# A merged four-sample transformer kernel: generation on VectorE in independent neighbours, chains in single steps, head weights on GpSimd, another merge table

## The diff under test

In the generation, each VectorE operation used to wait for the one just ahead of it; now the operations are reordered (with more temporaries), and each waits only for its own operands. The base chain becomes six steps instead of two, and each round's angles, rotations and products become finer steps. The chains of the norms (`ln_stats`, `ln_aggr`), of the routing weights, of the text head weights (`topw`, `topz`, `topn`, `topv`), of `s4_out` and of the quantisation become single steps as well, which the merge can place apart. Adding epsilon in the norms moves from VectorE to GpSimd. The sum of the four weighted heads moves from VectorE to GpSimd for 14 of the 16 text tiles: one product over 128x308, one addition over 128x154 and one over 128x77, in place of four VectorE operations over 128x77. ORDER is a new table.

```diff
-    out = [("kgen_base", 0, 0), ("kgen_base", 0, 1)]
+    out = [("kgen_base", 0, n) for n in range(6)]
     for dh in range(ND + 1):
         if dh < ND:
-            out += [("kgen_ang", 0, dh), ("kgen_rot", 0, dh), ("kgen_sin", 0, dh)]
+            out += [("kgen_ang", 0, dh), ("kgen_rnd", 0, dh), ("kgen_rot", 0, dh), ("kgen_sin", 0, dh)]
         if dh >= 1:
-            out += [("kgen_mul", 0, dh - 1), ("kgen_mm", 0, dh - 1)]
+            out += [("kgen_mul", 0, dh - 1), ("kgen_tab", 0, dh - 1), ("kgen_amp", 0, dh - 1), ("kgen_mm", 0, dh - 1)]
...
-            out.append(("topw", b, t))
+            out += [("topw", b, t), ("topz", b, t), ("topn", b, t), ("topv", b, t)]
...
+    return [("idft", b, h), ("s4_out", b, h), ("s4_add", b, h), ("ln_stats", b, ffn), ("ln_aggr", b, ffn),
             ("ln_apply", b, ffn), ("norm_T", b, ffn), ("ffn_up", b, h), ("ffn_down", b, h),
-            ("ln_stats", b, out), ("ln_apply", b, out), ("ln_stats", b, quant), ("ln_apply", b, quant),
-            ("quant", b, h), ("quant_T", b, h), ("quant_mm", b, h)]
+            ("ln_stats", b, out), ("ln_aggr", b, out), ("ln_apply", b, out), ("ln_stats", b, quant), ("ln_aggr", b, quant),
+            ("ln_apply", b, quant), ("quant_max", b, h), ("quant_sc", b, h), ("quant_inv", b, h), ("quant", b, h), ("quant_int", b, h),
+            ("quant_T", b, h), ("quant_mm", b, h)]
...
-S H2 M W5 S W3 H W K F4 H2 K H3 F M H3 K6 H K2 H K H5 K2 H9 K8 H5 W4 K H W E2 H E2 H K E2 H E2 H E K E K H2 E4 C E2
-K E3 H E H E3 C H3 E3 K E2 C K E6 C H2 E C E H E4 H E2 C E3 H E4 H E C E10 H3 C H E6 C H C H5 E2 U2 H E H E C E H2
...
-E C E2 C E O T2 E3 T E O E2 O T C2 U5 T7 O T2 O T O T6 W2 T Z W2 Z T2 O Z2 O W7 Z O4 Z3 O2 Z2 O Z O2 W O Z2 O Z2 O
-Z2 O W Z O Z W
+H S H M H S K5 W2 F2 H3 F3 K H2 K2 M K H5 K4 H K2 W6 H5 K4 H3 K2 H4 K2 H2 K7 H2 K H3 K W2 K W4 H2 K2 E2 K H3 E2 K H2 E
+H2 E4 K H E4 K3 E5 H2 K C2 E2 H2 E2 H3 K C K H E12 C E H C E3 H E2 C E H E3 H E5 H C E8 H E C U4 H3 C E3 U H2 T H E3 H
...
+T2 E O E5 T3 C T E7 O2 T2 C T O2 E3 U E9 C E4 O2 T3 C E2 C2 O U4 T5 U T6 U T2 O T O T O T4 O T4 W T3 Z4 W2 T2 O Z5 O
+W4 Z O3 W O3 Z4 O Z2 O Z O3 Z O3 Z3 W3 O2 Z2 O Z W O3 W Z6 W O Z O Z
 """
...
-            def gelem(name, ins):
+            def made(name, ins):
                 ins.then_inc(g_dve, 1)
-                dve.wait_ge(g_dve, GD[name])
...
-                    dve.wait_ge(ln_st[k], n)
+                if kind == "ln_aggr":
+                    k = norm_of(i)
+                    dve.wait_ge(ln_st[k], turn(b, i))
                     for t in tiles_of(b, i):
                         ins = dve.bn_aggr(mv[k][:, t, :], st[k][:, t, :])
                     ins.then_inc(ln_mv[k], 1)
-                    dve.wait_ge(ln_mv[k], n)
-                    dve.tensor_scalar(ve[k][:, r], mv[k][:, r, 1], EPS, None, ALU.add).then_inc(ln_ve[k], 1)
...
+                        elif n >= 2:
+                            dve.wait_ge(top_w, 4 * (plain_until(n - 2) + 1))
...
+                if kind == "topz":
+                    n = b * T + i
                     dve.wait_ge(top_sel, n + 1)
-                    dve.tensor_reduce(TZ[:, a, 0, :], TE[:, a], AX, ALU.add).then_inc(top_z, 1)
+                    dve.tensor_reduce(TZ[:, n % 2, 0, :], TE[:, n % 2], AX, ALU.add).then_inc(top_z, 1)
+                if kind == "topn":
+                    n = b * T + i
                     dve.wait_ge(top_z, n + 1)
-                    dve.reciprocal(TZ[:, a, 1, :], TZ[:, a, 0, :]).then_inc(top_zi, 1)
+                    dve.reciprocal(TZ[:, n % 2, 1, :], TZ[:, n % 2, 0, :]).then_inc(top_zi, 1)
+                if kind == "topv" and summed(b, i):
+                    n = b * T + i
+                    a = n % 2
                     dve.wait_ge(top_zi, n + 1)
-
-                    if n == 0:
-                        dve.wait_ge(tm_ready, 1)
-                    dve.tensor_scalar(TZ[:, a, 2, :], TZ[:, a, 1, :], TM[:, n:n + 1], 1.0 / H1, ALU.mult, ALU.mult)\
-                       .then_inc(top_w, 1)
-                    if summed(b, i):
-                        continue
-                    dve.wait_ge(top_w, n + 1)
-                    if n >= 2:
-                        k, m = FILL[("am_T", (n - 2) // T, (n - 2) % T, 0)]
-                        dve.wait_ge(side_full[k], m + 1)
-                    for h in range(H1):
-                        if h == 0:
-                            dve.tensor_scalar(AM[:, a, 0:NK], TE[:, a, h, :], TZ[:, a, 2, h:h + 1], None, ALU.mult)\
-                               .then_inc(top_acc, 1)
-                        else:
-                            dve.wait_ge(top_acc, plain_until(n) * H1 + h)
-                            dve.scalar_tensor_tensor(AM[:, a, 0:NK], TE[:, a, h, :], TZ[:, a, 2, h:h + 1], AM[:, a, 0:NK],
-                                                     ALU.mult, ALU.add).then_inc(top_acc, 1)
+                    dve.tensor_scalar(TZ[:, a, 2, :], TZ[:, a, 1, :], TM[:, n:n + 1], None, ALU.mult)\
+                       .then_inc(top_v, 1)
...
+                if kind == "quant_max":
+                    n = turn(b, i)
+                    dve.wait_ge(ln_out["quant"], n)
+                    dve.tensor_reduce(qa[:, 0, part(b, i)], xnorm["quant"][:, part(b, i)], AX, ALU.max, apply_absolute_value=True)\
+                       .then_inc(q_amax, 1)
+                if kind == "quant_sc":
+                    r = part(b, i)
+                    dve.wait_ge(q_amax, turn(b, i))
+                    dve.tensor_scalar(qa[:, 1, r], qa[:, 0, r], 1e-12, 1.0 / QMAX, ALU.max, ALU.mult).then_inc(q_scale, 1)
...
-                    gelem("d1", dve.tensor_tensor(g["t1"], gc("are"), gc("are"), ALU.mult))
-                    gelem("d2", dve.tensor_tensor(g["t2"], gc("aim"), gc("aim"), ALU.mult))
-                    gelem("d3", dve.tensor_tensor(g["t3"], g["t1"], g["t2"], ALU.add))
-                    gelem("dd", dve.reciprocal(g["dd"], g["t3"]))
+                    made("a32", dve.tensor_scalar(g["a32"], g["ar"], float(CC), None, ALU.mult))
+                    dve.wait_ge(g_dve, GD["uk"])
+                    made("r", dve.tensor_tensor(g["r"], g["un"], g["uk"], ALU.subtract))
+                    made("d3", dve.tensor_tensor(g["t3"], g["t1"], g["t2"], ALU.add))
+                    dve.wait_ge(g_dve, GD["r"])
+                    made("u32a", dve.tensor_scalar(g["t4"], g["r"], float(CC), None, ALU.mult))
+                    dve.wait_ge(g_dve, GD["d3"])
+                    made("dd", dve.reciprocal(g["dd"], g["t3"]))
...
-                    gelem(("y0", i), dve.tensor_tensor(G1a[:], u32, av, ALU.mult))
-
-                    dve.tensor_scalar(G1b[:], G1a[:], cc("cosoff"), ROUND, ALU.add, ALU.add).then_inc(g_dve, 1)
-                    gelem(("y1", i), dve.tensor_scalar(G1c[:], G1a[:], cc("sinoff"), ROUND, ALU.add, ALU.add))
-                    dve.scalar_tensor_tensor(G1b[:], G1b[:], ROUND, G1a[:], ALU.subtract, ALU.subtract).then_inc(g_dve, 1)
-                    gelem(("y", i), dve.scalar_tensor_tensor(G1c[:], G1c[:], ROUND, G1a[:], ALU.subtract, ALU.subtract))
+                if kind == "kgen_rnd":
+                    if i >= 2:
+                        dve.wait_ge(g_dve, GD["t4", i - 2])
+                    dve.wait_ge(g_dve, GD["y0", i])
+                    made(("x1", i), dve.tensor_scalar(G1b2[i % 2][:], G1a[:], cc("cosoff"), ROUND, ALU.add, ALU.add))
+                    made(("y1", i), dve.tensor_scalar(G1c2[i % 2][:], G1a[:], cc("sinoff"), ROUND, ALU.add, ALU.add))
+                    dve.wait_ge(g_dve, GD["e0", i])
+                    made(("e1", i), dve.tensor_scalar(G2b2[i % 2][:], G2a[:], cc("cosoff"), ROUND, ALU.add, ALU.add))
...
+                if kind == "kgen_tab":
                     G1b, G1c, G2b = G1b2[i % 2], G1c2[i % 2], G2b2[i % 2]
-                    p1 = ga["p1"][:, DH * i:DH * (i + 1)].unsqueeze(2).broadcast_to((P, DH, CA))
-                    p2 = ga["p2"][:, DH * i:DH * (i + 1)].unsqueeze(2).broadcast_to((P, DH, CA))
-                    dve.wait_ge(g_act, GA["s2", i])
-                    gelem(("t1", i), dve.tensor_tensor(G1b[:], G1b[:], p1, ALU.mult))
-                    gelem(("t2", i), dve.tensor_tensor(G1c[:], G1c[:], p2, ALU.mult))
-                    gelem(("t3", i), dve.tensor_tensor(G1b[:], G1b[:], G1c[:], ALU.add))
                     dve.wait_ge(g_act, GA["e2", i])
-                    gelem(("t4", i), dve.tensor_tensor(G1d[:], G1d[:], G1b[:], ALU.mult))
-                    gelem(("tab", i), dve.tensor_tensor(G2c[:], G2c[:], G2b[:], ALU.mult))
+                    made(("tab", i), dve.tensor_tensor(G2c[:], G2c[:], G2b[:], ALU.mult))
+                    dve.wait_ge(g_dve, GD["t2", i])
+                    made(("t3", i), dve.tensor_tensor(G1b[:], G1b[:], G1c[:], ALU.add))
+                if kind == "kgen_amp":
+                    dve.wait_ge(g_dve, GD["t3", i])
+                    made(("t4", i), dve.tensor_tensor(G1d[:], G1d[:], G1b2[i % 2][:], ALU.mult))
...
```

(127 more changed lines are left out.)

137 lines of the change are left out of this document (57 added, 80 removed).

## What the kernel has to compute

```python
x = x + xattn0(layernorm(x), ctx)        # 16 heads, 77 keys, softmax
x = x + moe(layernorm(x))                # router, best 2 of 8 experts, 128 -> 512 -> 128
x = x + xattn1(layernorm(x), ctx)        # text block, below
x = x + int8_ffn(layernorm(x))           # lhs / (absmax / 127), rounded, times quantised rhs

# inside xattn1, for x of (4, 512, 128), 4 heads, 77 keys
topv, topi = jax.lax.top_k(scores, 32)
probs = jax.nn.softmax(topv, axis=-1)
attn = jnp.zeros_like(scores).at[bi, hi, ti, topi].set(probs)
attn_mean = attn.mean(axis=1)
c_t = (attn_mean @ V) * text_mask
x = layernorm(x_text) * (1 + gate * scale_in) + gate * shift_in      # scale, shift from c_t
dtA = dt[:, None] * A                                                # A, C complex, 128 x 64
dC = C * (jnp.exp(dtA) - 1.0) / A
K = 2.0 * jnp.einsum('dn,dnl->dl', dC, jnp.exp(dtA[:, :, None] * jnp.arange(512))).real
y = irfft(rfft(x, 1024) * rfft(K, 1024))[:512] + x * D_skip          # then film, FFN with gelu, layernorm
```

## The kernel as it stood

| | us |
|---|---|
| median of 3 runs (528.61 to 530.84) | 529.92 |
| span of the profiled execution | 526.6 |
| PE busy | 460.6 (87%) |
| DVE busy | 423.3 (80%) |
| ACT busy | 256.1 (49%) |
| POOL busy | 115.1 (22%) |
| share of PE in the chain that ended last | 78% |
| share of DVE in it | 15% |

### One profiled run, no edit

How to read it: one execution, slowest core, us unless ns; L and a number is a source line. 1 busy time by engine, 2 the same in 40 slices (tenths; PEclk the granted TensorE clock), 3 DMA queues, 4 the chain that set the end, 5 groups by cost and what they waited for, 6 DMA issues and landing times.

```text
span 526.6 us, 9308 instructions
## 1 busy us (share of the span) xinstructions
PE 460.6 (87%) x3057; PEld 362.2 (69%) x3057; DVE 423.3 (80%) x1765; ACT 256.1 (49%) x544; POOL 115.1 (22%) x189
## 2 busy tenths in 40 slices
PE   6703288999999999999999999999999999959863
PEld 5402225899957888856888878757878889646752
DVE  4589997857415589997999999798988789998867
ACT  3515558754463565554535665552565544632040
POOL 6801032320020030003004215300212340332121
PEclk9965558999999999999999999999999999987996
DMA  7230096004000004000000300000000000000000
GB/s 200 39 60 2 1 299 207 2 2 60 4 2 1 1 11 52 4 1 2 2 1 1 61 1 4 2 21 0 2 2 0 3 22 0 2 1 1 21 0 20
DMA packets 16179, 14.69 MB, mean 28 GB/s; under 512 B 1211, under 2 KB 14275, under 8 KB 16132
## 3 DMA queue, kind: packets, MB, share of 16 engines
q1 hardware_dynamic: 16132, 14.11, 11.5%
HBM read 8.79 MB, written 1.05 MB: 19 GB/s over the span
## 4 chain that ended last, share of the span: by engine, by line
PE 78%; DVE 15%; issue 2%; ACT 2%; POOL 1%; DMA 1%; DVEq 0%; POOLq 0%; ACTq 0%
PE moe_y L976 21%; PE moe_h L964 21%; PE moe_h L986 5%; PE side L1034 3%; PE side L923 3%; PE side L921 3%; PE side L1020 3%; PE side L1046 2%; PE side L1067 2%; PE side L820 2%; PE side L1089 1%; PE side L1055 1%; PE side L1000 1%; PE side L898 1%; DVE area L1476 1%
## 5 line engine op out<-in xcount | busy, mean ns | idle before, releaser
L1200 ACT ACTIVATE HT<-moe_h,W 128x256 f32<-128x256 f32 x256 | 115.4, 473 | 100.7 <-PE moe_h L964 100.2
L976 PEld LDWEIGHTS moe_y<-W,HT 128*128 128x128 f32 x1024 | 131.7, 192 | 9.5 <-issue 3.1
L964 PE MATMUL moe_h<-xnT_moe,W 128*128 128x256 f32 x512 | 137.2, 383 | 0.0
L976 PE MATMUL moe_y<-W,HT 128*128 128x128 f32 x1024 | 135.1, 276 | 0.0
L964 PEld LDWEIGHTS moe_h<-xnT_moe,W 128*128 128x128 f32 x512 | 87.0, 191 | 14.7 <-issue 6.7
L1449 DVE SCALAR_TENSOR_TENSOR X<-moe_y,RW,X 128x128 f32<-128x128 f32 x128 | 38.7, 343 | 17.0 <-PE moe_y L976 16.0
L1476 DVE MATCH_REPLACE8 area<-TOP,area 128x77 f32<-128x77 f32 x192 | 40.6, 223 | 0.0
L1463 DVE MAX8 TOP<-area 128x8 f32<-128x77 f32 x192 | 31.3, 225 | 0.0
L986 PE MATMUL moe_h<-W 128*128 128x256 f32 x112 | 30.6, 429 | 0.0
L1390 DVE TENSOR_REDUCE mx<-side 128x6 f32<-128x462 f32 (+1 forms) x48 | 24.7, 579 | 5.3 <-PE side L882 5.2
L1186 ACT ACTIVATE PT<-side 128x512 f32<-128x512 f32 x40 | 22.6, 601 | 11.4 <-PE side L898 11.4
(11 more groups left out here) (335 smaller groups left out, 825.2 us busy)
## 6 DMA issues: line engine op xcount, KB each, us to landing
W<-in_w SPq DMA_DIRECT2D x8, 512.0 KB, 8.2
QA<-Q SPq DMA_DIRECT2D x24, 128.0 KB, 4.1
X<-in_x SPq DMA_DIRECT2D x4, 256.0 KB, 7.5
KM<-area SPq DMA_DIRECT2D x6, 160.0 KB, 4.6
out_dram<-FO SPq DMA_DIRECT2D x3, 256.0 KB, 2.3
V<-in_vpack SPq DMA_DIRECT2D x1, 579.0 KB, 8.9
area<-in_gpack SPq DMA_DIRECT2D x1, 576.0 KB, 7.3
FW<-in_dftf SPq DMA_DIRECT2D x1, 512.0 KB, 7.0
```

The lines of the kernel that those rows point to most:

```text
L964: pe.matmul(moe_h[n % 2][:, 0:HS], W1[:, e, c * P:(c + 1) * P], xnT_moe[:, b % 2, h * HS:(h + 1) * HS], start=True, stop=True).then_inc(mo ...
L976: mm = pe.matmul(moe_y[m % 2][:, t * P:(t + 1) * P], HT[:, m % 2, c, t * P:(t + 1) * P], W2[:, e, c, :], start=(c == 0), stop=(c == HC - 1))
L1200: act.activation(HT[:, m % 2, c, :], moe_h[n % 2][:, 0:HS], ACT.Relu, bias=wc("b1")[:, e * HC + c:e * HC + c + 1]).then_inc(moe_h_ready, 1)
```

## Measured

| | before | after |
|---|---|---|
| median, us | 529.51 | 516.40 |
| range of four runs, us | 528.61 to 530.84 | 515.38 to 518.90 |
| span of the profiled execution, us | 526.6 | 514.9 |
| start of the first expert matmul | 95.97 | 82.79 |
| end of the last expert matmul | 454.25 | 440.04 |

The account below looks back on a forecast made before the run. TensorE was taken to bound the kernel from about 100 us to the experts' end, VectorE to count in the prologue. 529.9 - 11 (earlier experts) - 3 (end) + 1 (norms) = 517 us, range 508 to 526.

Parts of the forecast that it names:

- the head weights on GpSimd: In the text tiles: moving this work from VectorE to GpSimd gives little but slack; no time was assigned.
- The place in the queue: In the prologue: row-maxima subtraction goes ahead of the first products and the second rotation in VectorE's queue, some 6 us less.
- The overlap of independent neighbours: In VectorE's prologue: some 30 pairs of independent operations ahead of the subtraction give an estimated 3 us.
- The earlier base chain: In the prologue: the exponential of dt, for which the chain idled 3.74 us, is asked for earlier, saving up to 3 us.
- The experts: From about 100 us to the experts' end: TensorE sets the time; VectorE work taken out there is worth almost nothing.
- The way to lose: At 14 tiles: TensorE waits 1.1 us each on GpSimd's queue or longer weight chain; 15 us lost, near 532 us; slower 0.06.
- The end: After the experts: some 3 us gained by fewer warm-up matmuls, 1 us over the tail allowed for the norms.
- fewer warm-up matmuls ahead of the inverse transform: At the end: 16 instead of 28, which stood in the chain with 6.10 us; part of some 3 us less.
- one step of them fewer ahead of that: At the end: one warm-up step fewer ahead of that place, counted within the same some 3 us less.
- 1 us lost by the norms: In the tail: adding epsilon on GpSimd puts one more step in each norm's chain there, 1 us allowed.

## Review

### Why the prediction came out right in its sum and not in three of its steps

The kernel became 2.4% faster because TensorE got to the first expert matmul 13.18 us earlier, at 82.79 instead of 95.97 us. That start hangs on one small VectorE operation, the subtraction of the row maxima of sample 0, without which no score can start: it moved from 63.27 to 49.21 us, and the attention behind it took about as long as before (33.58 instead of 32.70 us). The prediction had named this mechanism, and 11 us for it. Taken back alone, the place of this step, the missing waits and the head weights on GpSimd each cost 10 to 14 us where the whole change gains 13.1 us, so these times cannot be added up.

- **The place in the queue.** Predicted: some 6 us, as the subtraction goes ahead of the products and the second rotation. Moved back behind them, it came 5.88 us later, the first expert matmul 7.43 us later in the traced execution, and the kernel took 530.50 us. This step holds. The attention also lost its full clock there, as the warm-up matmuls ended 5.55 us before the scores, and why the untraced executions took 5 us more than the traced one stays open.
- **The overlap of independent neighbours.** Predicted: 3 us, from about 30 pairs. With each generation operation again waiting for the one ahead of it, the subtraction came 5.80 us later and the kernel took 526.87 us. With all the new operations under the old table, the way from the base chain to the subtraction took 5.65 us less than before, which is nearly the same. The term was sized at about half of what it is: more operations than the pairs that were counted lost their wait, and each lost wait saves about 0.12 us (0.33 to 0.21 us from start to start). The Trainium skill, in "VectorE: DVE Perf Modes", section "The DRAIN you can't avoid", says that the next operation starts before the pipe of the one ahead is empty if it is not held. This trace agrees: without the wait the second operation started at 16.78 us, while the first ran from 16.57 to 16.85 us. The same section reports for eight copies that a semaphore behind each costs nothing extra. For these operations the measurement decides: each one signals a semaphore in either kernel, and having each wait for the one ahead cost 5.80 us ahead of the subtraction.
- **The earlier base chain.** Predicted: up to 3 us. It started 4.07 us earlier; the subtraction came 14.06 us earlier, and beside the two shares above 14.06 - 5.88 - 5.80 = 2.4 us are left for it. That agrees with the forecast, but it is only a remainder: no run takes this step back alone.
- **The clock of the first attention.** Not in the prediction. The new table also puts 24 warm-up matmuls right ahead of the scores, and the scores started at a granted clock of 1.00 where it had been 0.50. With these matmuls moved behind the attention, the subtraction stayed in its place (49.14 us), the first expert matmul came 7.13 us later (89.92 us) and the kernel took 524.43 us. Of the 7.13 us, 3.3 us are a cost of where the matmuls went, and 3.63 us is the most that the full clock was worth, net of the 1.1 us by which the matmuls delay the scores.
- **The experts.** Predicted: TensorE sets this stretch, and VectorE's relief there is worth almost nothing. It took 357.25 us after 358.28 us, with 29 us less VectorE work in the kernel. That holds as a result, but what the prediction said of the head weights, that moving them to GpSimd gives little but slack, fell. With these operations back on VectorE under the new table, the stretch took 364.95 us and the kernel 527.24 us: TensorE waited up to 2.64 us for VectorE's additions. The kernel before had room for this work on VectorE (358.28 us); under the new table there is none, so the move is a condition of the new table, worth 7.70 us in it.
- **The way to lose.** The prediction's strongest way to the other side, TensorE waiting on GpSimd's in-order queue, is real: under the old table, with all the new operations, TensorE waited 2.75 us for a head weight that stood behind other GpSimd work, the experts took 363.26 us, and the kernel 532.31 us, slower than before. Under the new table no such wait is left in the experts.
- **The end.** Predicted: 3 us gained by fewer warm-up matmuls ahead of the inverse transform and one step of them fewer ahead of that, 1 us lost by the norms, 2 us in all. It became 2.51 us longer: the step failed. The chain of waits charged 6.10 us to the 28 warm-up matmuls because they came last, but the spectrum on VectorE was finished at nearly the same time. With 16 matmuls TensorE waited 2.46 us for the spectrum instead; with 28 put back, the inverse transform started 6.35 us behind the start of the warm-up, as with 16 (6.36 us), and the kernel's time did not change measurably. The step fewer ahead of the last film product seems to have cost time: behind 12 matmuls instead of 16 TensorE stood idle for 1.30 us, its granted clock then fell to 0.55, and the film product (1.90 instead of 1.10 us, of which 0.75 us delayed the transform) and the forward transform (4.55 instead of 3.62 us) make up some 1.7 us of the 2.51 us. In the two kernels measured here with 16 matmuls in that place the transform took 3.62 us, in the six with 12 of them 4.55 to 5.19 us; no run puts these four back alone. Of the rest, 0.6 us lie in the text part (the stretch from the last expert matmul to the forward transform, 31.77 instead of 30.39 us) and stay open, and 0.18 us behind the start of the inverse transform, where the norms are. The head weights on GpSimd are not seen to be a cause: with them on VectorE the text part took 33.05 us.

The sum was near (517 predicted, 516.4 measured) by luck, because the errors offset each other: in the profiled executions the prologue was better by 2.2 us than forecast and the experts by 1.0 us, the end worse by 4.5 us. Their spans differ by 11.70 us and the medians by 13.1 us, so that the remaining 1.4 us lie between one profiled execution and the median of the runs.

### What to carry to other kernels

Where an engine works through a full queue, look for the one operation that another engine's start hangs on, and give it its place ahead of bulk work that nobody waits for yet. Moving work to an idle engine and re-merging the order are one change: each alone can lose what both together gain. Before taking filler out of a chain of waits, look for what would end the wait next; if it ends at the same time, the filler was free. But look also at what runs behind the filler: here shorter filler left an idle stretch and the work behind it ran at a lower clock.

### What the runs showed of the hardware

Operations of GpSimd and VectorE that ran side by side took longer, now the one and now the other. A GpSimd product of 128x512 took 1.06 us in the profile after the change, and VectorE's operation beside it 1.59 us where its like took 0.74 us; beside the next GpSimd product (2.24 us) a VectorE operation took 2.40 us where its like took 0.69 us. With the warm-up matmuls moved, the same product took 3.83 us, for all but its last 0.9 us beside VectorE operations back to back that kept their times (0.68 and 1.22 us). With the subtraction moved back, VectorE was idle beside the product, which took 1.06 us: so 3.83 us is a lengthened time, and 1.06 us is not. The Trainium skill, in "GPSIMD Engine Reference", section "Specifications", says that GpSimd shares its SBUF interfaces with VectorE. These durations agree with it.

A short wait of TensorE cost more than itself. Behind waits of 2.64 us and 2.75 us the granted clock fell from 1.00 to 0.60 and then 0.50, and the next expert matmuls took 1.78 instead of 1.05 us and 1.69 instead of 1.03 us.
